# Convolution mixer with experts: v laid out beside the last products, taps sent singly, and the gated sums in another order

**Profile.** One profiled execution on the slowest core, in us unless ns is written; L12 is line 12 of the kernel. 1 busy time (PEld: TensorE's weight loads), 2 busy tenths in 40 slices (PEclk: granted clock), 3 DMA queues, 4 the chain that ended last, 5 costly groups with the idle time before them and its releaser, 6 DMA issues. The chain is left out here.

```text
span 4071.7 us, 79074 instructions
## 1 busy us (share of the span) xinstructions
PE 3061.0 (75%) x21582; PEld 2016.1 (50%) x21582; DVE 3283.0 (81%) x7151; ACT 2591.4 (64%) x6555; POOL 2998.3 (74%) x3494
## 2 busy tenths in 40 slices
PE   6699974777777777777777487877777777887777
PEld 3466654666666666666666243333333333433333
DVE  4477764888888888888889588888888888888888
ACT  2366655777777777777777466656555556666665
POOL 1243344888888888888888787778787777777778
PEclk8899996555555555555555689999899999999999
DMA  3477666555555555555553421323122121323110
GB/s 148 121 228 234 200 187 157 147 149 146 149 147 148 147 150 147 149 146 148 147 150 100 170 102 61 117 67 117 60 97 82 63 102 64 117 69 115 61 40 34
DMA packets 710342, 507.44 MB, mean 125 GB/s; under 512 B 374869, under 2 KB 671925, under 8 KB 704694
## 3 DMA queue, kind: packets, MB, share of 16 engines
q1 hardware_dynamic: 709814, 501.50, 41.0%
HBM read 312.17 MB, written 188.77 MB: 123 GB/s over the span
## 5 line engine op out<-in xcount | busy, mean ns | idle before, releaser
L1467 ACT ACTIVATE part<-pair,gate 128x128 f32<-128x128 f32 x2304 | 656.9, 370 | 624.7 <-PE pair L1366 501.4
L960 PE MATMUL pair<-t_w,v_t 55*96 55x96 f32 x8192 | 851.6, 389 | 164.1 <-ACT sv L1010 130.4
L960 PEld LDWEIGHTS pair<-t_w,v_t 55*96 55x96 f32 x8192 | 754.6, 268 | 256.8 <-ACT sv L1010 160.2
L908 POOL TENSOR_TENSOR rstd<-var,mhalf 96x8 f32<-96x8 f32 x384 | 765.4, 1993 | 39.6 <-DVE var L1084 23.8
L1018 ACT ACTIVATE y_t<-y_t,rstd 96x128 f32<-96x128 f32 x1536 | 505.2, 405 | 358.5 <-POOL rstd L908 358.4
L1661 DVE SCALAR_TENSOR_TENSOR acc<-pair,gate,acc 128x128 f32<-128x128 f32 x1728 | 606.2, 351 | 61.6
L1072 DVE TENSOR_TENSOR y_t<-sv,y_t 96x768 f32<-96x768 f32 x512 | 486.9, 968 | 179.8 <-ACT sv L1010 166.7
L969 PE MATMUL bank<-ident,y_t 96*128 96x96 f32 x1536 | 351.0, 382 | 333.2 <-POOL y_t L917 316.1
L1529 POOL TENSOR_TENSOR part<-part 128x256 f32<-128x256 f32 x576 | 431.7, 749 | 193.4 <-ACT part L1467 190.1
L917 POOL TENSOR_TENSOR y_t<-y_t 96x512 f32<-96x512 f32 x384 | 398.3, 1037 | 189.5 <-ACT y_t L1018 99.7
L1366 PE MATMUL pair<-ew_hi,tok_hi 128*128 128x512 f16 x1152 | 458.9, 398 | 104.7 <-DVE acc L1661 103.8
(11 more groups left out here) (232 smaller groups left out, 6311.0 us busy)
## 6 DMA issues: line engine op xcount, KB each, us to landing
v_s<-v_tokens SPq DMA_DIRECT2D x768, 96.0 KB
u_s<-u_tokens SPq DMA_DIRECT2D x384, 192.0 KB, 2.6
xc<-in_x SPq DMA_DIRECT2D x32, 1152.0 KB, 6.5
v_tokens<-o_v SPq DMA_DIRECT2D x192, 192.0 KB, 2.5
u_tokens<-o_u SPq DMA_DIRECT2D x192, 192.0 KB, 2.6
z_cols<-zt SPq DMA_DIRECT2D x192, 192.0 KB, 2.7
z_rows<-zt SPq DMA_DIRECT2D x192, 192.0 KB, 2.7
zc<-z_cols SPq DMA_DIRECT2D x8, 4608.0 KB, 13.6
```

The lines of the kernel that those rows point to most:

```text
L908: nc.gpsimd.tensor_tensor(rstd[0:LINE, n % 3, :, :], var[0:LINE, n % 3, :, :], mhalf[0:LINE, 0:1].unsqueeze(2).to_broadcast([LINE, CH, 2]) ...
L960: mm = nc.tensor.matmul(out[:, :, c, :], v_t[VR * r:VR * r + VK, k % 2, o, :, c], t_w[VR * r:VR * r + VK, o * CB + c, :].rearrange("p (m d ...
L1467: last = nc.scalar.activation(part[:, s % PR, e, :], pair[1][:, s % 2, e * C:(e + 1) * C], ACT.Copy, scale=gate[:, p, s, 4 + e:5 + e])
```

**Old kernel.**

- time, median of 3 runs: 4078.71 us (4073.13 to 4078.71)
- profiled execution: 4073.54 us, span 4071.7 us
- busy share of the span: PE 75%, DVE 81%, ACT 64%, POOL 74%
- 560 to 640 us (end of the projection, start of the mixer): of 80 us, PE busy 37.37, DVE 30.36, ACT 36.86, POOL 31.88
- 1000 to 2100 us (mixer): of 1100 us, PE 797.46, DVE 977.30, ACT 831.26, POOL 952.10; granted TensorE clock 0.50
- 2400 to 3900 us (experts): of 1500 us, PE 1164.97, DVE 1252.43, ACT 895.56, POOL 1178.51; granted clock 0.94

**Reference program.**

```python
def _mixer(x, W_in, b_in, dw_w, dw_b, gamma, beta, W_out, b_out):
    u, v = jnp.split(x @ W_in.T + b_in, 2, axis=-1)
    u = jax.nn.silu(u)
    v = jax.nn.silu(depthwise_conv_7_taps(v, dw_w) + dw_b)     # along the sequence
    y = layer_norm(u * v) * gamma + beta
    return y @ W_out.T + b_out

x = x + 0.25 * (the four orders of _mixer(ln_channels(x)), turned back)
t = ln_tokens(tokens(x))
p, i = top_k(softmax(t @ router_w + router_b), 2); p = p / sum(p)
t_out = tokens(x) + sum_k p[k] * (t @ expert_w[i[k]] + expert_b[i[k]])
```

**Modification.** In the projection the tap rows are sent one after each store instead of all ahead of the first store. The loads of v for the first two halves, and POOL's copies that lay them out, are issued from product step 144 on, in a memory that the third image buffer shared until then; products start one step later, and the last ones alternate between two pairs of accumulators. In the mixer ACT does its scaling after the first of each step's two `sv`, not before it. In the experts stage the products, gates and sums of experts 4 to 7 run one step ahead; DVE starts its chain from that sum and writes `fin` itself, so that POOL's third addition falls away; the subtraction that gives `z_lo` moves from DVE to POOL; and the gates are formed one slot earlier. `load_v` goes on as `mixer`'s function of that name did before.

```diff
+        inner = ExitStack()
+        with inner:
+            t_w = inner.enter_context(nc.sbuf_tensor("t_w", [128, C // 2, 2 * HL], F32))
+            shared = inner.enter_context(nc.sbuf_tensor("shared", [128, VT_SIZE + VS_SIZE + US_SIZE], F32))
+            v_t = shared[:, 0:VT_SIZE].rearrange("p (a o l c) -> p a o l c", a=2, o=NQH, l=LINE)
+            v_s = shared[:, VT_SIZE:VT_SIZE + VS_SIZE].rearrange("p (b l c) -> p b l c", b=VB, l=VL)
+            u_s = shared[:, VT_SIZE + VS_SIZE:VT_SIZE + VS_SIZE + US_SIZE].rearrange("p (b l c) -> p b l c", b=US, l=CH)
+            x_last = shared[:, 0:N]
+            t_raw = shared[:, N:N + 2 * HL * C // 2].rearrange("p (m n) -> p m n", n=C // 2)
+            s_vs = [inner.enter_context(nc.semaphore(f"v_chunk_loaded_{k}")) for k in range(VB)]
+            s_us = [inner.enter_context(nc.semaphore(f"u_chunk_loaded_{k}")) for k in range(US)]
+            s_vc = inner.enter_context(nc.semaphore("v_chunk_laid_out"))
+            s_one = inner.enter_context(nc.semaphore("v_ones_set"))
...
+def load_v(sp, g, hh, ch):
+    v_d, v_s, s_vs, s_vc = g["v_d"], g["v_s"], g["s_vs"], g["s_vc"]
+    i, k = divmod(hh, 4)
+    if hh * VCH + ch >= VB:
+        sp.wait_ge(s_vc, hh * VCH + ch - VB + 1)
...
+def load_u(sp, g, hh, n):
+    u_d, u_s, s_us = g["u_d"], g["u_s"], g["s_us"]
+    i, k = divmod(hh, 4)
+    src = u_d[i, :, :].rearrange("(h w) c -> h w c", w=W)
+    p0 = k % 2 * HL + n * CH
+    src = src[:, p0:p0 + CH, :] if k < 2 else src[p0:p0 + CH, :, :].rearrange("h w c -> w h c")
+    sp.dma_start(u_s[0:LINE, n % US, :, :], src).then_inc(s_us[n % US], 16)
+
+
+def lay_out_v(nc, g, k, ch):
+    return nc.gpsimd.tensor_copy(g["v_t"][0:VR + VK, k % 2, :, ch * VL:(ch + 1) * VL, :],
+                                 g["v_s"][0:VR + VK, ch % VB, :, :].rearrange("p j (g c) -> p g j c", c=CB))
...
-        ULAG = LAG + 2
+        ULAG = LAG + 3
+        LATE = G + 3 - ULAG
+
+        def product_banks(t):
+            return (bank[0], bank[1]) if t >= LATE and t % 2 else (v_bank, u_bank)
...
+        def image(i):
+            return x_last if i % XB == XB - 1 else xc[:, i % XB, :]
 
         def x_chunk(t):
             i, n = divmod(t, NTB)
-            return xc[:, i % XB, n * TB:(n + 1) * TB]
+            return image(i)[:, n * TB:(n + 1) * TB]
...
+                def tap_row(r, m):
+                    if m < HL:
+                        sp.dma_start(t_raw[VR * r + m:VR * r + m + TAPS, 2 * m:2 * m + 2, :], taps[:, r, :, :]).then_inc(s_td, 16)
+                    else:
+                        row = VR * r + VW
+                        sp.dma_start(t_raw[row:row + 1, :, :], cb_row[:, r:r + 1, :].to_broadcast([1, 2 * HL, C // 2])
+                                     ).then_inc(s_td, 16)
+
                 sp.wait_ge(s_wd, MX_TAPS)
                 sp.wait_ge(s_tz, 1)
-                for r in range(2):
-                    for m in range(HL):
-                        sp.dma_start(t_raw[VR * r + m:VR * r + m + TAPS, 2 * m:2 * m + 2, :], taps[:, r, :, :]).then_inc(s_td, 16)
-                    row = VR * r + VW
-                    sp.dma_start(t_raw[row:row + 1, :, :], cb_row[:, r:r + 1, :].to_broadcast([1, 2 * HL, C // 2])
-                                 ).then_inc(s_td, 16)
                 for t in range(G):
                     store(t)
                     i, n = divmod(t, NTB)
                     if i + XB < B and n % PC == PC - 1:
                         load(i + XB, n // PC)
-                sp.wait_ge(s_pad, 32 * B)
+                    if t < 2 * (HL + 1):
+                        tap_row(*divmod(t, HL + 1))
+                    if t == MIX_STEP:
+                        sp.wait_ge(s_pad, 32 * B)
+                        sp.wait_ge(s_one, 1)
+                        for k in range(OR):
+                            sp.wait_ge(s_out[k], 32 * NTB // OR)
+                    if t >= MIX_STEP and (t - MIX_STEP) % 2 == 0 and t < MIX_STEP + 4 * VCH:
+                        load_v(sp, g, *divmod((t - MIX_STEP) // 2, VCH))
+                for n in range(US):
+                    load_u(sp, g, 0, n)
...
+                    if t == TAP_STEP + 8:
+                        pool.wait_ge(s_tw, 8)
+                        nc.gpsimd.memset(v_s[:, :, :, :], 1.0).then_inc(s_one, 1)
+                    if t >= MIX_STEP + V_WAIT and (t - MIX_STEP) % 2 == 0:
+                        k, ch = divmod((t - MIX_STEP - V_WAIT) // 2, VCH)
+                        pool.wait_ge(s_vs[ch % VB], v_loaded(0, k, ch))
+                        lay_out_v(nc, g, k, ch).then_inc(s_vc, 1)
                 pool.wait_ge(s_tw, 8)
+                for ch in range(VCH - V_WAIT // 2, VCH):
+                    k = 1
+                    pool.wait_ge(s_vs[ch % VB], v_loaded(0, k, ch))
+                    lay_out_v(nc, g, k, ch).then_inc(s_vc, 1)
+                pool.wait_ge(s_vc, 2 * VCH)
...
+                    vb, ub = product_banks(t)
                     if t >= 1:
-                        pe.wait_ge(s_u, t)
-                        pe.wait_ge(s_v, t)
+                        free = t - 1 if t > LATE else t
+                        pe.wait_ge(s_u, free)
+                        pe.wait_ge(s_v, free)
...
-TAP_STEP = 30
+TAP_STEP = 110
+MIX_STEP, V_WAIT = 144, 6
...
-                sp.wait_ge(s_one, 1)
+                def load_next_u(hh, n):
+                    sp.wait_ge(s_su, hh * HCH + n - US + 1)
+                    load_u(sp, g, hh, n)
+
+                for n in range(US, HCH):
+                    load_next_u(0, n)
...
-                nc.gpsimd.memset(v_s[:, :, :, :], 1.0).then_inc(s_one, 1)
-                for k in range(2):
-                    for ch in range(VCH):
-                        pool.wait_ge(s_vs[ch % VB], v_loaded(0, k, ch))
-                        v_out(k, ch)
...
-                        if s >= 1:
-                            scale(at, k, s - 1)
-                        elif not first:
-                            scale(at.then(-1), k - 1, HCH - 1)
+                        if s < FIRST:
+                            if s >= 1:
+                                scale(at, k, s - 1)
...
                         for o in groups_of(s):
                             if ahead >= 1:
                                 conv_out(at.then(1), o)
                             if o % 2 == 0:
+                                scale(at, k, s - 1)
                                 z_out(at, s - ZOUT)
...
-        GATE0 = BT - 5
+        GATE0 = BT - 6
...
-                def expert(at, p, t):
+                def expert(at, p, t, half, free, done):
+                    after(pe, free, at(BT, t - 1))
                     ts = slice(t * 128, (t + 1) * 128)
-                    for half, (free, done) in enumerate(((s_acc, s_ea), (s_part, s_eb))):
-                        after(pe, free, at(BT, t - 1))
-                        o = pair[half][:, t % 2, :]
-                        es = slice(half * 4, half * 4 + 4)
-                        for k, (a, b) in enumerate(((tok_hi, ew_hi), (tok_hi, ew_lo), (tok_lo, ew_hi))):
-                            mm = nc.tensor.matmul(o, a[:, p, ts], b[:, es, :].rearrange("p e c -> p (e c)"),
-                                                  start=(k == 0), stop=(k == 2))
-                        mm.then_inc(done, 1)
+                    es = slice(half * 4, half * 4 + 4)
+                    for k, (a, b) in enumerate(((tok_hi, ew_hi), (tok_hi, ew_lo), (tok_lo, ew_hi))):
+                        mm = nc.tensor.matmul(pair[half][:, t % 2, :], a[:, p, ts], b[:, es, :].rearrange("p e c -> p (e c)"),
+                                              start=(k == 0), stop=(k == 2))
+                    mm.then_inc(done, 1)
...
-                        expert(at, p, s)
+                        if s < BT - 1:
+                            expert(at, p, s + 1, 1, s_part, s_eb)
+                        elif ahead >= 1:
+                            expert(at.then(1), (k + 1) % 2, 0, 1, s_part, s_eb)
+                        expert(at, p, s, 0, s_fin, s_ea)
...
+                def gated(at, p, t):
+                    if t == 0:
+                        act.wait_ge(s_gate, at(1, 1))
+                    act.wait_ge(s_eb, at(BT, t + 1))
+                    after(act, s_fin, at(BT, t + 1 - PR))
+                    for e in range(4):
+                        last = nc.scalar.activation(part[:, t % PR, e, :], pair[1][:, t % 2, e * C:(e + 1) * C], ACT.Copy,
+                                                    scale=gate[:, p, t, 4 + e:5 + e])
+                    last.then_inc(s_part, 1)
...
+                def z_low(at, n):
+                    pool.wait_ge(s_zh, at(KC, n + 1))
+                    nc.gpsimd.tensor_tensor(z_lo[:, n % ZR, :], zr[:, n, :], z_hi[:, n % ZR, :], ALU.subtract
+                                            ).then_inc(s_zl, 1)
...
+                def part_sum(at, t):
+                    pool.wait_ge(s_part, at(BT, t + 1))
+                    p = part[:, t % PR, :, :]
```

(120 more changed lines are left out.)

53 lines of the change are left out of this document (20 added, 33 removed).

**Effect.** Run time went down by 2.6%.

The kernel took 3970.54 us (median of 4 runs, 3965.84 to 3978.35) against 4077.13 us of before beside it: a ratio of 0.9744, interval 0.9728 to 0.9761. The execution profiled is the fastest of the four, and the kernel before took 4074.29 and 4074.18 us beside the later runs, so differences of less than some 5 us between runs are not read.

What follows compares the result with a forecast made beforehand. Limits differ by stage: DVE's waits in the projection, DVE behind ACT's sv in the mixer, PE and POOL in the experts stage. 75 + 60 + 70 = 205 us off 4,078.7 gives 3,874 us, range 3,780 to 3,975.

Steps and rivals of the forecast that it cites:

- the taps: Projection: sending the tap rows singly takes away about 33 us of DVE's 35.3 us wait behind one store.
- the start of the mixer: Projection's end: early layout of v, 28 us, and alternating accumulators, 14 us, added together as 42 us.
- the mixer: Mixer: first sv ahead of ACT's scaling wins half of DVE's 112.3 us wait, 60 us.
- the experts stage: Experts stage: z_lo leaves DVE and POOL loses its sum fin; 68 us by nine steps a block, left at 70 us.
- the four accumulators: Projection's last product steps: alternating accumulators take perhaps half of DVE's 29.1 us wait for the product, 14 us.
- the layout's term: Convolution's start: laying v out beside the last products takes 28 us of the 33.7 us wait for v.
- PE sets the pace of some 13 of a block's 36 steps: Experts stage: PE bounds some 13 of 36 steps of one block, where nothing is won.
- The way to a slower kernel: Experts stage: POOL, given 192 z_lo (148 us), becomes the limit; mixer wins nothing: 4,152 us; slower 0.04.

**Why the prediction was right in direction and range and twice too large.**

What made the kernel faster, by runs that undo one part each: sending the 98 transfers of the convolution's taps one by one is worth 32.1 us (4002.67 us with the burst put back, 3970.54 us without it), and ACT's new order in the mixer 32.2 us (4002.72 us with the old order). The rest comes from an earlier start of the convolution and from shorter blocks in the experts stage. Three things kept it from more. In the mixer POOL filled up (95% busy), and its copies and DVE's instructions made each other longer. At the projection's end the loads of v, in the same transfer queue as the stores, took back what the accumulators had won. And z_lo, the low part of the sums that the experts stage projects, delayed that stage by 16 us once POOL formed it.

The time fell into the range only just, 4.5 us below its upper edge. One term of the sum came out as forecast, the taps; the start of the mixer gave 12.7 of 42 us, the mixer 37.4 of 60, and the experts stage 23.6 of 70.

**The tap burst: right.** The prediction read a wait of 35.3 us behind one store as time that the whole program loses, and put 33 us on it. The projection's last h_lo, the low part of the normalised tokens, came 34.0 us earlier, and with the burst put back the wait (34.6 us) and the time (32.1 us) returned. The trace of before shows the cause in the row of the tap transfers (count, then duration in ns as least, median and most, first and last start):

```profile
L277 SPq DMA_DIRECT2D t_raw<-taps x96: 688/689/1257, 77.3 to 148.6; - x96
```

SP was taken for 0.69 us by each of 96 transfers of 3.5 KB, 71 us in all, while the DMA engines moved 3 to 11 GB/s until the first large stores came. The stores stood behind them in SP's program.

**The start of the mixer: two terms added that take from each other.** The prediction gave 28 us to laying v out early and 14 us to the four accumulators, and added them. The mixer's first root came 46.7 us earlier, 34.0 us of it by the last h_lo, so together they gave 12.7 us. With v loaded and laid out behind the products instead, the products did end 14.3 us sooner, at 564.2 us; with the loads beside them that gain was gone, and DVE waited 28.9 us for stores to leave its buffers. The products then ended 48.3 us sooner than before the change; the taps took 33 to 37 us of this in the run that puts the burst back, so 11 to 16 us are left for the accumulators. Their term was thus sized about rightly, but the same stretch also had to carry the loads, which the prediction put in as a mere discount. And the layout's term fell short of the 33.7 us that the convolution had waited for v, because other work was next in line: the convolution began 58.8 us earlier (589.6 against 648.4 us) but the first sv only 46.6 us, since ACT has twelve silus of u to do first and began them at 590.9 us, with three buffers for u loaded ahead.

**The mixer: right mechanism, size too large because POOL and DVE got in each other's way.** The prediction took half of a wait of 112.3 us in 1,500 us, that of DVE for ACT's sv, as won: 60 us. It was 37.4 us in the profiled executions, all of it from ACT's order: with the old order the mixer took 1596.8 us, as it had before (1597.8 us). Of the wait, 88.9 us were still there. The step that failed is the price of two nearly full neighbours: the half was to allow for POOL and ACT being nearly full, but not for instructions that get longer. POOL was busy 952.10 of 1100 us before and 1045.11 after, with 804 instructions for 786: its copies of v went from 684 to 823 ns, and its reciprocal roots from 1989 to 2097 ns (old order and new, same tiles). DVE's product went from 967 to 1000 ns. With POOL's copies cut to one of 16 groups of channels, the rest convolved from old data, the mixer lost a further 106.9 us, so the copies held it up and not ACT. Whether they did so by POOL's own time or by DVE's stays open: POOL then had 193 us less to do, and DVE some 94 us less by estimate, since its variance took 174 ns for 361 and its product 956 for 1000. Two stretches of the timelines (start us, us, engine, line) show the pairs of copies, first before, where DVE formed the variance and then waited:

```profile
1526.24 1.16 POOL L901 COPY v_t<-v_s 119x512 f32<-119x512 f32 x2
...
1526.44 0.44 DVE L1084 TENSOR_SCALAR var<-stats 96x8 f32<-96x8 f32 x1
...
1527.20 2.02 DVE L1072 TENSOR_TENSOR y_t<-sv,y_t 96x768 f32<-96x768 f32 x2 [0.32 <-ACT sv L1010]
```

then after, where DVE's products, started earlier, run beside them:

```profile
1514.52 0.94 DVE L1119 TENSOR_TENSOR y_t<-sv,y_t 96x768 f32<-96x768 f32 x1
1514.52 1.97 POOL L204 COPY shared<-shared 119x512 f32<-119x512 f32 x2
...
1516.01 1.28 DVE L1119 TENSOR_TENSOR y_t<-sv,y_t 96x768 f32<-96x768 f32 x1 [0.56 <-ACT sv L1055]
```

Instructions of DVE and POOL that used to follow each other now overlap: POOL's pair takes 0.81 us longer, and the product that starts beside the second copy takes 1.28 us for 0.94. The variance suffers likewise, and did so before the change: 0.17 us at its shortest, but 0.44 us in the median before and after, and 0.17 us in the median with the copies cut short. That an overlap is the cause is read from these durations and from the copy's return to 684 ns with the old order; no run took the overlap alone away. The Trainium skill, SBUF — State Buffer, section "Who interferes with whom", says that a DVE instruction with two inputs in SBUF contends with a GpSimd instruction that reads SBUF, that the contention is an exclusive lock, and that the order of issue decides which of them blocks. DVE's product here has two such inputs and POOL's copy reads one, and the trace agrees: the pair's 0.81 us more is less than the 0.94 us of one product.

**The experts stage: one cost left out, one gain too large.** The prediction put 70 us on moving z_lo from DVE to POOL and dropping POOL's third sum. They came out as 23.6 (39.7 won from the first expert product on, 16.1 lost ahead of it). The prediction saw that z_lo would fall on a busy POOL, but looked only at the blocks. With z_lo back on DVE the kernel took 3945.72 us, 25 us less, and 15.4 us of that in the prologue: POOL fills two tiles with constants there, 15.55 us, and the eleventh z_lo of the first block's twelve came to stand behind them. In the blocks the term was 68 us, nine steps by 0.475 us, 4.3 us a block; measured were 2.4 us a block. There POOL's step did become shorter, from some 2.6 to 2.1 us in the chains of one block, but seven such steps stand in the chain after the change, where nine did before. No run puts POOL's third sum back, so that the 2.4 us come from it is read from the chains alone. With z_lo back on DVE a block was 0.6 us shorter; how the rest of the missing 1.9 us divides is open.

The prediction also said that PE sets the pace of some 13 of a block's 36 steps and that nothing is won there, and this was right in kind. With one of three expert products left out, a block became 3.5 us shorter, while 143.6 us of work put back on DVE made it no longer. The chain of one block after the change shows both engines at the block's start:

```profile
2945.95 0.68 POOL part L1590
2946.82 0.31 issue
2947.13 1.19 POOL zr L1569
2948.32 0.87 POOL z_lo L1574
...
2956.76 0.49 PE bank L1360 x3
2957.24 0.65 PE bank L1366 x2
2957.89 0.65 PE bank L1373 x2
2958.53 1.29 PE pair L1411 x6
```

A step of POOL takes 3.24 us and most steps of PE 3.07, so the first four steps go at POOL's pace and the next nine at PE's: 42.5 us (2939.4 to 2981.9 us) where PE alone held 42 us before. Moving z_lo from DVE to POOL took work from an engine that was not the limit there and gave it to one that became it.

**The way to a slower kernel** was put by the prediction as POOL becoming the limit where PE was, with z_lo costing its full 148 us and the mixer winning nothing. POOL did become the limit in the experts stage, but at 3.24 against 3.07 us a step and for some four steps of a block, 0.7 us a block; with z_lo back on DVE a block was 0.6 us shorter. The dearer loss was the order of POOL's program in the prologue.

**What to carry to other kernels.**

When two engines are both close to full, a wait taken from one is worth only what the other has left; read the second engine's busy share, and expect the instructions of both to get longer when they overlap more. Before moving work to another engine, read that engine's whole program for long one-off instructions that the work will stand behind, in the prologue above all. Many tiny transfers ahead of a large one cost the issuing engine's time, as the 71 us for 98 small ones did here: send them between the large ones. Gains that need the same stretch of the transfer queue should not be added up.

**What the runs showed of the hardware.**

In the kernel before, a transfer of 3.5 KB kept SP for 0.69 us in the median, longer than the 0.36 and 0.49 us that the stores of v and of u, 192 KB each, took it. Two of POOL's copies of one shape took 1.16 us while DVE formed the variance and waited, and 1.97 us beside DVE's products with two inputs in SBUF. DVE's variance of 96x8 took 0.17 us in the median with POOL's copies cut short, and 0.44 us with the full ones. And with one of three expert products left out, the mean granted clock in 2400 to 3800 us was 0.84 of full speed (2.4 GHz), against 0.91 with all three; one expert product took 442 ns in the mean instead of 411, which took back a part of what the shorter work gave.
